# GNN block: two unit ticks moved ahead of the last lookups' wait and of the factor sums' chain

### Which function is being tuned?

```python
edge_index = jnp.stack([src, dst])
h = jnp.maximum(_layernorm(x, axis=-1), 0.0)
x = x + _L0_gnn_ref(h, edge_attr_32, src, dst, ...)   # attention weights, segment sum by dst, relu
h = jnp.maximum(_layernorm(x, axis=-1), 0.0)
x = x + _L1_gnn_ref(h, src, dst, ...)                 # fc, h[src] * out_deg**-0.5, segment sum by dst
h = jnp.maximum(_layernorm(x, axis=-1), 0.0)
x = x + _L2_gnn_ref(h, edge_index, ...)               # two convolutions with self loops
h = jnp.maximum(_layernorm(x, axis=-1), 0.0)
x = x + _L3_gnn_ref(h, edge_index, ...)               # two convolutions with self loops, then relu
```

### Which lines change?

On DVE `late` is cut in two. Its first part (the wait for all but the last 8 lookups, and their addresses) comes behind the `tail` of the first of the two ticks; the second part (the wait for the last 8 lookups, their addresses, the factors and the sums) comes behind the second tick. PE's `late` goes behind both ticks, and on the DMA queue of SyncE (SP) the ticks' loads and stores go ahead of the wait for the sums. ACT's queue holds the same in the same order. No instruction is added or taken away.

```diff
-                def late():
-
-                    for name, lo, hi_ in (("addr", 0, TILES - LOOK_LAST), ("all", TILES - LOOK_LAST, TILES)):
+                def late(first_part):
+
+                    def addresses(name, lo, hi_):
                         c = slice(lo, hi_)
-                        if lo == 0:
-                            v.wait_ge(s["looked"], 16 * (late_looks - LOOK_LAST))
-                        else:
-                            v.wait_ge(s["looked_last"], 16 * LOOK_LAST)
                         link(v.tensor_copy(val[:, 0, c], C["found"][:, c, 0]))
...
                         mark[name] = done[0]
+
+                    if first_part:
+                        v.wait_ge(s["looked"], 16 * (late_looks - LOOK_LAST))
+                        addresses("addr", 0, TILES - LOOK_LAST)
+                        return
+                    v.wait_ge(s["looked_last"], 16 * LOOK_LAST)
+                    addresses("all", TILES - LOOK_LAST, TILES)
                     link(v.tensor_copy(C["osc"][:, :], C["found"][:, :, 1]))
...
-                        if st == "A":
-                            late()
                     for t in ticks[i]:
                         if g == n - 1 or t > ticks[i][0]:
                             head(t)
                         tail(t)
+                        if (st, g) == ("A", n - 1) and t == ticks[i][0]:
+                            late(True)
+                    if (st, g) == ("A", n - 1):
+                        late(False)
...
@@ sync
                         if st == "A":
+                            for t in ticks[i]:
+                                keep_local(t)
+                                tick(t)
                             sp.wait_ge(s["late"], mark["so"])
...
-                        for t in ticks[i]:
-                            keep_local(t)
-                            tick(t)
+                        if st != "A":
+                            for t in ticks[i]:
+                                keep_local(t)
+                                tick(t)
...
@@ tensor
-                    if st == "A" and g == n - 1:
-                        late()
                     for t in ticks[i]:
...
+                    if st == "A" and g == n - 1:
+                        late()
```

### Where does the old version spend its time?

The page is one execution under the profiler, slowest core; times in us unless marked ns, Lnnn a source line. Parts: engine busy times, 40 slices in busy tenths (PEclk is TensorE's granted clock), DMA queues, the critical chain, the costliest instruction groups (busy, mean ns, idle before and its releaser), DMA issues.

```text
span 2443.7 us, 26381 instructions
## 1 busy us (share of the span) xinstructions
PE 1785.7 (73%) x6414; PEld 872.1 (36%) x6414; DVE 1845.2 (76%) x3016; ACT 1377.4 (56%) x3086; POOL 1781.6 (73%) x1776
## 2 busy tenths in 40 slices
PE   3888888874998588878999878868999788860000
PEld 1333333322444244334444334434444344430000
DVE  6999998746888488986999688886999799960000
ACT  2766676632887365546888655546888666620000
POOL 6777777776777777736777577756777577777776
PEclk9999999986999799978999888988999899975555
DMA  3344443224776354434444356654444455440000
GB/s 71 90 124 129 127 123 97 71 75 132 233 240 216 115 182 128 133 115 107 129 131 130 102 167 188 184 170 115 128 130 129 112 139 136 129 133 22 23 21 20
DMA packets 223229, 302.24 MB, mean 124 GB/s; under 512 B 78896, under 2 KB 85165, under 8 KB 222952
## 3 DMA queue, kind: packets, MB, share of 16 engines
q1 hardware_dynamic: 166632, 249.64, 31.3%
q0 software_dynamic: 56448, 50.92, 11.6%
HBM read 156.13 MB, written 144.91 MB: 123 GB/s over the span
## 4 chain that ended last, share of the span: by engine, by line
DVE 23%; POOL 21%; issue 14%; PE 10%; ACT 6%; DMA 1%; DVEq 0%; POOLq 0%; SPq 0%; ACTq 0%
POOL mn_ring L529 13%; POOL out_dram L1889 8%; DVE node_h L1407 5%; PE bank L1197 5%; DVE mn_total L1581 4%; DVE node_x L1431 2%; DVE node_h L1452 1%; DVE mn_ring L1566 1%; ACT node_square L1326 1%; DVE node_mean L1414 1%; DVE mn_scaled L1597 1%; ACT node_std L1310 1%; PE bank L1206 1%; PE bank L1201 1%; PE bank L1191 1%
## 5 line engine op out<-in xcount | busy, mean ns | idle before, releaser
L529 POOL DMA_INDIRECT mn_ring<-slot_rows,addr_i x980 | 976.8, 997 | 390.4 <-issue 295.5
L1197 PE MATMUL bank<-node_x,center 128*128 128x512 f32 x492 | 250.8, 624 | 97.0 <-DVE node_h L1407 92.7
L1326 ACT ACTIVATE node_square<-bank 128x512 f32<-128x512 f32 x246 | 145.9, 593 | 222.6 <-PE bank L1197 222.6
L1201 PE MATMUL bank<-node_square,mean 128*128 128x512 f32 x492 | 265.5, 622 | 3.4 <-ACT node_std L1305 2.7
L1206 PE MATMUL bank<-node_h,wconv 128*128 128x512 f32 x492 | 266.1, 624 | 0.3 <-DVE mn_sums L1719 0.3
L529 POOL DMA_INDIRECT found<-node_table,look_i x196 | 209.7, 1070 | 74.9 <-issue 62.8
L529 POOL DMA_INDIRECT xin<-in_x_dram,src_i x192 | 195.2, 1017 | 64.3 <-issue 57.6
L529 POOL DMA_INDIRECT xin<-in_x_dram,dst_i x192 | 196.5, 1023 | 58.5 <-issue 58.5
L1889 POOL DMA_INDIRECT out_dram<-keep,scat_i x196 | 193.1, 985 | 62.5 <-issue 62.5
L1211 PE MATMUL bank<-node_act,wconv 128*128 128x512 f32 x442 | 230.9, 605 | 1.9 <-ACT node_act L1320 1.9
L1320 ACT ACTIVATE node_act<-bank,bias 128x512 f32<-128x512 f32 x246 | 170.5, 693 | 86.0 <-PE bank L1206 86.0
(11 more groups left out here) (337 smaller groups left out, 3807.0 us busy)
## 6 DMA issues: line engine op xcount, KB each, us to landing
out_dram<-node_rows SPq DMA_DIRECT2D x98, 256.0 KB, 3.4
mn_rin<-res SPq DMA_DIRECT2D x96, 256.0 KB, 3.6
slot_rows<-node_rows SPq DMA_DIRECT2D x96, 256.0 KB, 2.1
slot_rows<-keep SPq DMA_DIRECT2D x96, 256.0 KB, 2.3
mn_fcol<-f_rows SPq DMA_DIRECT2D x192, 128.0 KB
res<-mn_x SPq DMA_DIRECT2D x72, 256.0 KB, 3.0
node_x_in<-in_x_dram SPq DMA_DIRECT2D x64, 256.0 KB, 3.0
mn_ring<-slot_rows,addr_i POOLq DMA_INDIRECT x980
```

The lines of the kernel that those rows point to most:

```text
L529: return eng.indirect_dma_start(out=dest, out_offset=None, in_=table, in_offset=bass.IndirectOffsetOnAxis(ap=index, axis=0))
L1197: pe.matmul(bank[i][:, :], C["center"][:, :], src, start=True, stop=True).then_inc(s["centered"][i], 1)
L1201: pe.matmul(bank[4][:, :], C["mean"][:, :], nd.square[:, i - 1, :], start=True, stop=True) \
L1326: act.activation(nd.square[:, i - 1, :], bank[i][:, :], ACT.Square).then_inc(s["squared"][i], 1)
```

### What were the times without the change?

| what | value |
|---|---|
| median of 3 runs | 2442.53 us (2442.11 to 2446.15) |
| span of the profiled execution | 2443.7 us |
| busy DVE / PE / POOL / ACT | 1845.2 / 1785.7 / 1781.6 / 1377.4 us |
| part of the chain that ended last: DVE / POOL / issue / PE | 23% / 21% / 14% / 10% |
| stages A, B end near (from the span's start) | 804 us, 1105 us |

### What happened to the run time?

Change in run time: -0.16%.

The changed kernel takes 2441.79 us (median of 20 runs, 2437.71 to 2444.33), the kernel before 2444.74 us (median of 20 runs; its first three had a median of 2442.53). The ratio is 0.9984, with a 95% interval of 0.9978 to 0.9991. By this ratio the kernel is 3.9 us faster (2.2 to 5.4 us by the interval); the two medians as they stand differ by 2.95 us. Either is under the bound of 0.2%, but clear of no change.

What follows compares the result with a forecast made beforehand. The prediction took POOL's fetches for B as the tighter bound: 7.5 us of lead at group 2, less 1 to 2 us of later start, left about 6 us. Its sum was 2442.5 - 6.5 = 2436 us, range 2430 to 2441.

Steps and rivals of the forecast that it cites:

- the 20.75 us of ACT's idle time: Between A and B: the ticks' first relu can start at 803.45 instead of 824.20, 20.75 us earlier.
- the chain's cost: On DVE behind the ticks: the second part of the address, factor and sum work takes 7.7 us.
- B's first product near 829: At B's start on DVE: the first factor product could start near 829, 11.5 us earlier than 840.51.
- 2 to 4 us given back on the engines: At B's start: the sums' open way through DRAM and PE probably at its lower clock cost 2 to 4 us.
- POOL 1 to 2 us late: At B's start: addresses come near 814 or 815, so B's fetches, begun at 813.16 before, start 1 to 2 us later.
- about 6 us left at group 2: At B's group 2: 7.5 us of lead less the 1 to 2 us later fetches leaves about 6 us of gain.
- the lead: At B's group 2: rows in at 845.5 and used at 852.99, 7.5 us ahead of use.
- 2.2 us of landing: At B's group 2: about 2.2 us of landing added to 24 fetches at 1.255 us each.
- from group 3 on the engines keep the pace: In B from group 3: engines take about 10.6 us a group, so the gain should be carried to the end.
- faster by over 0.2%: Whole kernel: the case of a gain over 0.2%, given a chance of 0.74.
- within 0.2%: Whole kernel: the case of a change no larger than 0.2%, given a chance of 0.20.

### Why was the prediction right in its direction and too large in its gain?

**The main cause.** With the two ticks moved into idle time, the first scan of stage B (each group of B has one scan on DVE) came 13.6 us earlier. But B also needs the rows that POOL fetches one tile at a time, and POOL's fetches did not start earlier; they started 2.0 us later. Both are counted from A's last scan, since A ended 2.17 us later in the trace after than in the one before, by spread alone. So DVE caught up with the fetches, and from there the rows set what was left of the gain: 6.0 us at group 2 (groups are counted from 0), 4.1 us at group 5 and 4.0 us at B's last scan. The step from 6.0 to 4.1 us is a slower landing of fetched rows at group 5. In the time the gain is 3.9 us (2.2 to 5.4). The time followed the fetches wherever they were moved. With the addresses put ahead of both ticks, so that the first fetch came 1.9 us earlier from A's last scan, the kernel took 2438.68 us (ratio to the kernel before 0.9976, 0.9966 to 0.9986). With the addresses behind both ticks and the first fetch 12.0 us later it took 2452.23 us (1.0029, 1.0017 to 1.0041), slower than the kernel before. With 8 of B's first 16 fetches left out it took 2437.26 us (0.9969, 0.9959 to 0.9979), while the same omission in the old order showed no change (1.0002, 0.9993 to 1.0011). Only the second of these is clear of the changed kernel by the times alone (its interval is 0.9978 to 0.9991); for the others the traces show it.

**Right: the 20.75 us of ACT's idle time, and nearly the chain's cost.** The ticks' first relu was forecast to follow A's last norm at once. It did, at 805.51, 0.1 us after the start of that norm's last step. The second part of the chain (the last 8 lookups' addresses, the factors and the sums) was put at 7.7 us and took 6.9 us (823.77 to 830.69).

**Right: B's first product near 829.** It came at 830.72 in a trace whose stage A ended 2.17 us later, so at 828.6 on the scale of the trace before.

**Near, and not what bound: 2 to 4 us given back on the engines.** This was the forecast price of PE's lower clock and of the sums' trip through DRAM. In the kernel with 8 fetches left out, where no group waits for rows, B lost 4.4 us of its first scan's gain by the third scan, a little over the range. The trip cost 0.5 us of it. Most of the rest goes with PE's clock: in that trace PE was granted 1.00 of its clock (2.4 GHz) until 830 us, 0.50 (1.2 GHz) from 831 to 843 and 1.00 again from 844; in the 4 us ahead of the fall, from 827 to 831, it had been busy for 1.1 us, with the chain's single small products, and from 834 to 843, ahead of the rise, for 8.2 of 9 us. B's first two products, on 512 columns, took 2.04 and 2.07 us there and 1.12 us each at the full clock in the kernel before. No run held the clock up, so this share is read from durations and not tested. The Trainium skill ("TensorE: Matmul & The Clock Gate", Part 1: The HAM clock gate) says that the clock is at half rate or full and none between, half being the resting state, released by activity. This trace agrees, as its 1 us stretches from 826 to 836 and from 842 to 847 show 0.50 or 1.00, and values between (0.63, 0.55) only in the two in which it changes. In the changed kernel itself most of this was hidden behind the wait for rows.

**Right, with some luck: POOL 1 to 2 us late, and about 6 us left at group 2.** The addresses were ready at 817.01, 814.8 on the scale of the trace before, where 814 or 815 was forecast. POOL stood still for 3.3 us until then, but its lookups ended 1.0 us earlier from A's last scan in this execution, so it was 2.0 us late. The product of group 2 gained 5.9 us. That the forecast hit it is in part two misses that cancel. It put the lead (the time from the rows' landing to their use) at 7.5 us, since it counted 2.2 us of landing from the end of the last fetch's whole 1.25 us, that is 3.5 us from its start; the rows were usable 2.5 us after the start, which makes 8.2 us (852.99 - 842.32 - 2.50). And at group 2 the last fetch came 2.3 us late, not 1 to 2.

The rows behind this and the next reading, first before, then after:

```profile
842.32 0.95 POOL L529 DMA_INDIRECT mn_ring<-slot_rows,addr_i  x1 [0.31 <-issue]
...
873.62 0.95 POOL L529 DMA_INDIRECT mn_ring<-slot_rows,addr_i  x1 [0.30 <-issue]
...
881.51 2.45 SPq L1153 DMA_DIRECT2D slot_rows<-node_rows  x4
...
884.48 0.68 DVE L1561 TENSOR_TENSOR mn_ring<-mn_ring,osc 128x512 f32<-128x512 f32 x1
```

```profile
846.76 0.94 POOL L529 DMA_INDIRECT mn_ring<-slot_rows,addr_i  x1 [0.30 <-issue]
...
877.64 2.59 SPq L1153 DMA_DIRECT2D slot_rows<-node_rows  x4
...
877.86 0.94 POOL L529 DMA_INDIRECT mn_ring<-slot_rows,addr_i  x1 [0.30 <-issue]
...
882.55 0.69 DVE L1561 TENSOR_TENSOR mn_ring<-mn_ring,osc 128x512 f32<-128x512 f32 x1 [1.87 <-DMA mn_ring<-slot_rows,addr_i]
```

**Wrong: from group 3 on the engines keep the pace, so the gain left at group 2 is carried to the end.** This is the step that failed, and the term that it had wrong is the landing, put at one value for every group. The pace did hold: in the kernel before, the time from the start of a group's last fetch to the use of its rows was 10.7 us at group 2, 10.8 to 10.9 us at groups 3, 5 and 6, and 13.1 us at group 4. But in the changed kernel the rows of group 5 landed 4.7 us after the start of their last fetch (877.86 to 882.55), where those of group 2 took 2.5 us (846.76 to 849.26). Of the 10.86 us at group 5 (884.48 - 873.62), 4.7 go to the landing and 2.1 to the later fetches, which leaves 4.1 us, and this is what the scans show from group 5 to the end. At group 6 the landing was longer still, 5.4 us, and its product waited 0.5 us; but its scan came no later for it.

The landing at group 5 was not that long before the change. In the kernel before, the queue of POOL's fetches moved 32 packets, as many as one fetch has, from 875.25 to 875.75 and none after them until 876.50, so the rows had landed about 2.1 us after the start of that last fetch (an estimate from the packets, as nothing waited there). What changed is what lies beside the fetch. Before, SyncE issued the ticks' next four row stores (256 KB each) at 881.51, 7.9 us after it; in the changed kernel it did so at 877.64, 0.2 us ahead of it, because from A's last scan the stores had moved 6.0 us forward, with the engines that feed them, and the fetch 2.1 us back. The DMA engines were 96% busy during that landing, and 22% in the same 4.7 us behind the fetch in the kernel before. The kernels with the addresses ahead of and behind both ticks had the stores 0.2 us ahead of the same fetch too, and its landing took 4.5 and 4.7 us. That the stores made the landing long is read from these rows; no run moved them.

What the profile's duration of a fetch is bears on this. The Trainium skill ("Perfetto Trace Analysis", section on the DMA instruction of SWDGE, GPSIMD) says that the recorded end of a DMA issued by GpSimd is when its descriptors have been written, and not when the data has moved. The trace agrees: the fetches are 0.94 us long in the timeline, and where DVE waited for them their rows were usable 2.5 to 5.4 us after their start.

**The size.** The forecast was 2436 us (2430 to 2441) with a gain of 6.5 us, the top of the 5.5 to 6.5 that 7.5 us less 1 to 2 gives, and faster by over 0.2% as the likeliest case. What came was 3.9 us, 0.16%, so not the likeliest case but the next one, within 0.2%. Against the three runs known at the time, 2442.53 us, the ratio gives 2438.6 us; the median of 2441.79 belongs with 20 runs of the kernel before at 2444.74.

### What carries over to other kernels?

When work is moved into idle time, ask what runs at its own pace beside it: the gain is the smallest lead that any later use has over its supply, looked up at every group and not at the first one that comes to mind. It falls at groups with less work ahead of them: from group 4 to group 5, with no tick between, the engines took 8.1 us and POOL 10.3 us for its eight fetches. And the landing read from the trace before is good only as long as the other transfers stay where they are: here the engines, moving 8 us closer to the fetches, brought their own stores onto one of them.

If a helper chain has a part that starts a slow producer (here 2.9 us of addresses for 188 of 196 fetches of 1.25 us), that part goes first, ahead of anything that merely fills time. In this kernel it fitted into the 3.98 us that DVE spent waiting anyway, and the first tick's tail came only 0.5 us later.

### What did the runs show of the hardware that was not expected?

A fetch of 128 rows of 256 bytes mostly takes POOL 1.25 us in a row (0.94 and a pause of 0.30): in B of the changed kernel 148 of the 195 steps from one fetch to the next are 1.24 to 1.26 us, and the others go up to 1.64. Its landing varies more, from 2.5 to 5.4 us after its start. In the changed kernel SyncE issues four row stores at 877.64, and from 880 to 883 us the DMA engines are as good as full. The windows of that kernel around the landings of groups 2 and 5 (stretch, length, busy PE, PEld, DVE, ACT, POOL, PE's clock, DMA share, GB/s):

```profile
846.00:850.00 4.00, 3.68 (x8) 0.97 (x6) 0.74 (x2) 1.26 (x3) 3.09 (x4) 1.00 0.14 27
...
880.00:883.00 3.00, 2.07 (x5) 0.68 (x4) 1.13 (x2) 1.11 (x2) 2.14 (x3) 1.00 1.05 400
```

During the landing of 2.5 us the DMA share was 0.14, and during that of 4.7 us 0.96. It is not the share alone: with 0.82 beside it a landing took 3.9 us (group 3) and with 0.87 another took 5.4 us (group 6). Whether moving the stores would free group 5 was not tried.
